# Experts: the first product with stationary weights, fetched per tile

**Trace summary.** The page is one execution under the profiler, slowest core; times in us unless marked ns, Lnnn a source line. Parts: engine busy times, 40 slices in busy tenths (PEclk is TensorE's granted clock), DMA queues, the critical chain, the costliest instruction groups (busy, mean ns, idle before and its releaser), DMA issues. The chain is left out here.

```text
span 2088.6 us, 28681 instructions
## 1 busy us (share of the span) xinstructions
PE 1784.9 (85%) x9483; PEld 1225.3 (59%) x9484; DVE 1029.3 (49%) x2020; ACT 668.1 (32%) x920; POOL 179.7 (9%) x239
## 2 busy tenths in 40 slices
PE   4999699999985599667999999999989619999991
PEld 3887466566555377445555555555556617777770
DVE  6664644464542122235567767866775412222223
ACT  5662222232321122111655655655561201111110
POOL 1000000000002200220000000000000062000045
PEclk9998665797865699857999999999996559999995
DMA  4450000000005111110000000000000951111123
GB/s 115 110 122 0 12 1 0 0 0 0 0 17 143 42 32 32 39 29 0 1 1 0 0 0 0 0 0 0 0 0 0 269 182 55 32 32 34 32 72 90
DMA packets 70370, 78.15 MB, mean 37 GB/s; under 512 B 6836, under 2 KB 59767, under 8 KB 70330
## 3 DMA queue, kind: packets, MB, share of 16 engines
q1 hardware_dynamic: 63420, 64.10, 11.4%
q0 software_dynamic: 6912, 13.58, 2.1%
HBM read 47.87 MB, written 29.79 MB: 37 GB/s over the span
## 5 line engine op out<-in xcount | busy, mean ns | idle before, releaser
L929 PE MATMUL a_ps_ring<-a_kmix,a_q_masked 102*92 102x368 f32 x768 | 253.7, 475 | 14.5 <-ACT a_kmix L1016 8.2
L1678 PE MATMUL ffn_ps_hid<-ffn_w,ffn_xt 96*128 (+1 forms) x632 | 226.5, 501 | 0.5 <-issue 0.5
L1728 ACT ACTIVATE ffn_hid<-ffn_ps_hid 128x768 f32<-128x768 f32 x79 | 64.1, 811 | 456.1 <-PE ffn_ps_hid L1678 456.1
L1089 DVE SCALAR_TENSOR_TENSOR a_mid<-a_maps,a_conv_wide,a_mid 92x368 f32<-92x368 f32 x336 | 200.9, 598 | 11.9
L1046 ACT ACTIVATE a_maps<-a_ps_ring 92x736 f32<-92x736 f32 x192 | 149.8, 780 | 118.0 <-PE a_ps_ring L929 118.0
L929 PEld LDWEIGHTS a_ps_ring<-a_kmix,a_q_masked 102*92 102x92 f32 x768 | 116.8, 159 | 118.4 <-issue 31.1
L1695 PE MATMUL ffn_ps_y<-ffn_w,ffn_hidT 128*128 x948 | 167.2, 326 | 2.5 <-DVE ffn_hidT L1740 2.5
L904 PE MATMUL a_ps_ring<-xT,a_kmixT 96*96 (+3 forms) x512 | 164.9, 474 | 0.0
L1678 PEld LDWEIGHTS ffn_ps_hid<-ffn_w,ffn_xt 96*128 96x128 f32 (+1 forms) x632 | 117.5, 196 | 68.6 <-issue 8.0
L1695 PEld LDWEIGHTS ffn_ps_y<-ffn_w,ffn_hidT 128*128 128x128 f32 x948 | 152.2, 190 | 3.5 <-issue 2.9
L1736 DVE COPY ffn_xt<-ffn_ps_x_turned 96x256 f32<-96x256 f32 x79 | 33.3, 421 | 214.1 <-PE ffn_ps_x_turned L1666 214.1
(11 more groups left out here) (237 smaller groups left out, 2640.5 us busy)
## 6 DMA issues: line engine op xcount, KB each, us to landing
x_half<-in_x SPq DMA_DIRECT2D x16, 1035.0 KB, 6.8
ffn_x_tile<-ffn_sorted_x SPq DMA_DIRECT2D x79, 96.0 KB, 1.9
ffn_sorted_y<-ffn_y SPq DMA_DIRECT2D x79, 96.0 KB, 1.6
ffn_sorted_x<-zeros SPq DMA_DIRECT2D x1, 5088.0 KB, 18.5
ffn_sorted_y<-zeros SPq DMA_DIRECT2D x1, 5088.0 KB, 21.1
ffn_w<-in_L_ffn_W SPq DMA_DIRECT2D x2, 2304.0 KB
ffn_w<-in_L_ffn_W SPq DMA_DIRECT2D x8, 576.0 KB
ffn_sorted_x<-zeros SPq DMA_DIRECT2D x1, 2496.0 KB, 10.3
```

The lines of the kernel that those rows point to most:

```text
L929: mm = pe.matmul(ring[job % 2][0:NN, j, 0:O1 * N], qm[:, p // 3, p % 3, b, :], kmix[:, p // 3, b, :, :], start=True, stop=True)
L1089: ins = dve.scalar_tensor_tensor(out=mid[p % 2][:, :, :], in0=m[:, :, o, :], scalar=const(p, W2 + o), in1=mid[p % 2][:, :, :], op0=ALU.mul ...
L1678: mm = pe.matmul(psH[s][:, half, 0:F // 2], xt[s][0:r, k, :], w1[k][0:r, :, :].rearrange("c e f -> c (e f)")[:, bass.ds(e * F + half * (F ...
L1728: act.activation(hid[s][:, :].rearrange("p (a f) -> p a f", a=2), psH[s][:, :, 0:F // 2], func).then_inc(h_kept[s], 1)
```

**Timings so far.**

| | us |
|---|---|
| median of 3 runs | 2070.62 |
| lowest, highest | 2070.58, 2086.08 |
| the profiled execution | 2090.36 |
| its span in the profile | 2088.6 |
| TensorE busy in the span | 1784.9 |
| VectorE, ScalarE busy | 1029.3, 668.1 |
| first product busy (632 passes) | 226.5 |
| second product busy (948 passes) | 167.2 |

**Computes.**

```python
# layer 0: E = 4, the best expert of each token
h = gelu(xt @ w1[e] + b1[e])        # 192 -> 768
y = h @ w2[e] + b2[e]               # 768 -> 192
# layer 1: E = 8, the two best, mixed by softmax weights
h = relu(x_flat @ W1[e] + b1[e]); y = h @ W2[e] + b2[e]
out = out + weights[:, e:e + 1] * y
```

**Modification.** The weights of the first product become the stationary operand, 128 of them at a time, and the turned rows stream, so the hidden values come out turned: `turn_hidden`, its PSUM and its copy by VectorE go. w1 and b1 are no longer kept in SBUF for all experts: the sync engine reads the tile's expert number and fetches that expert's w1 (two loads of 288 KB) and b1 (3 KB) into one of two slots, once the slot's former first product is done. b2 is broadcast to 128 partitions and added by VectorE as it copies y out of PSUM; the one-row product goes. ScalarE writes the hidden values straight to `hidT`, which now has two slots, as have the banks of turned rows and y.

```diff
-            w1 = [sb0(f"w1_{k}", [97, E, F]) for k in range(2)]
+            w1 = None
             w2 = sb0("w2", [128, E, FC, C])
-            b2 = sb0("b2", [1, E, C])
+            b2 = sb0("b2", [128, E, C])
...
-                for k in range(2):
-                    sp.dma_start(w1[k][0:CA, :, :], w1_d[:, CA * k:CA * k + CA, :].rearrange("e c f -> c e f")).then_inc(weights_in, 16)
-                sp.dma_start(w1[1][CA:CA + 1, :, :], b1_d.rearrange("(a e) f -> a e f", a=1)).then_inc(weights_in, 16)
                 for e in range(E):
                     sp.dma_start(w2[:, e, :, :], w2_d[e].rearrange("(q p) c -> p q c", p=128)).then_inc(weights_in, 16)
-                sp.dma_start(b2[:, :, :], b2_d.rearrange("(a e) c -> a e c", a=1)).then_inc(weights_in, 16)
+                sp.dma_start(b2[:, :, :], b2_d.partition_broadcast(128)).then_inc(weights_in, 16)
...
-            hid = [sb(f"hid{s}", [128, F]) for s in range(2)]
-            hidT = sb("hidT", [128, FC, 128])
+            hidT = [sb(f"hidT{s}", [128, FC, 128]) for s in range(2)]
+            w1_now = [[sb(f"w1_now{k}{s}", [97, F]) for s in range(2)] for k in range(2)]
             y = [sb(f"y{s}", [128, C]) for s in range(2)]
             wait_mark = sb("wait_mark", [128, 2, 8])
-            psX, psY = ps("x_turned", [128, 2, 256]), ps("y", [128, 2, 256])
+            psX = [ps(f"x_turned{s}", [128, 512]) for s in range(2)]
+            psY = [ps(f"y{s}", [128, 512]) for s in range(2)]
             psH = [ps(f"hid{s}", [128, 2, 512]) for s in range(2)]
-            psT = ps("hid_turned", [128, 2, 512])
...
+                def load_w1(n, s, ahead=0):
+                    e = sp.value_load(expert_of[0:1, bass.ds(n * 2 + s + ahead, 1)], min_val=0, max_val=E - 1)
+                    for k in range(2):
+                        sp.dma_start(w1_now[k][s][0:CA, :], w1_d.rearrange("e c f -> (e c) f")[bass.ds(e * C + CA * k, CA), :])\
+                          .then_inc(w1_in[s], 16)
+                    sp.dma_start(w1_now[1][s][CA:CA + 1, :], b1_d[bass.ds(e, 1), :]).then_inc(w1_in[s], 16)
...
+                def reload_w1(n, s):
+                    sp.wait_ge(h_done[s], n + 1)
+                    load_w1(n, s, 2)
 
                 for ahead in (0, 1):
                     load(0, ahead)
+                    load_w1(0, ahead)
                 for t in (0, 1):
                     reload(0, t)
                 with sp.Fori(0, BODY - 1) as i:
                     for s in range(2):
+                        reload_w1(i, s)
                         reload(i + 1, s)
                         store(i, s)
...
                 def first_product(n, s):
-                    e = expert(n, s)
-                    pe.wait_ge(x_kept[s], n + 1)
-                    for half in range(2):
+                    pe.wait_ge(w1_in[s], n * 48 + 48)
+                    pe.wait_ge(x_kept[s], n + 2)
+                    pe.wait_ge(h_kept[s], n + 1)
+                    for q in range(FC):
                         for k in range(2):
                             r = CA + k
-                            mm = pe.matmul(psH[s][:, half, 0:F // 2], xt[s][0:r, k, :],
-                                           w1[k][0:r, :, :].rearrange("c e f -> c (e f)")[:, bass.ds(e * F + half * (F // 2), F // 2)],
-                                           start=(k == 0), stop=(k == 1))
+                            mm = pe.matmul(psH[s][:, q // 3, 128 * (q % 3):128 * (q % 3) + 128],
+                                           w1_now[k][s][0:r, 128 * q:128 * q + 128],
+                                           xt[s][0:r, k, :], start=(k == 0), stop=(k == 1))
                     mm.then_inc(h_done[s], 1)
-
-                def turn_hidden(n, s):
-                    pe.wait_ge(h_kept[s], n + 1)
-                    for q in range(FC):
-                        mm = pe.transpose(psT[:, q // 3, 128 * (q % 3):128 * (q % 3) + 128], hid[s][:, 128 * q:128 * q + 128],
-                                          self.ident[:, :])
-                    mm.then_inc(t_done[s], 1)
 
                 def second_product(n, s):
                     e = expert(n, s)
-                    pe.wait_ge(y_kept[1 - s], n + 1 + s)
-                    pe.wait_ge(t_kept[s], n + 1)
+                    pe.wait_ge(h_kept[s], n + 2)
+                    pe.wait_ge(y_kept[s], n + 1)
                     for q in range(FC):
-                        pe.matmul(psY[:, s, 0:C], hidT[:, q, :],
-                                  w2[:, :, :, :].rearrange("p e q c -> p (e q c)")[:, bass.ds(e * (FC * C) + q * C, C)],
-                                  start=(q == 0), stop=False)
-                    pe.matmul(psY[:, s, 0:C], self.ones[0:1, 0:128], b2[:, :, :].rearrange("a e c -> a (e c)")[:, bass.ds(e * C, C)],
-                              start=False, stop=True).then_inc(y_done[s], 1)
-
-                pe.wait_ge(weights_in, 16 * (4 + E))
...
                 def step(n, s):
 
-
-                    turn_hidden(n, s)
                     first_product(n + s, 1 - s)
                     turn_x(n + 1, s)
                     second_product(n, s)
...
-                    act.activation(hid[s][:, :].rearrange("p (a f) -> p a f", a=2), psH[s][:, :, 0:F // 2], func).then_inc(h_kept[s], 1)
+                    act.wait_ge(y_done[s], n + 1)
+                    act.activation(hidT[s][:, :, :].rearrange("f (a q) p -> f a (q p)", a=2), psH[s][:, :, 0:F // 2], func)\
+                       .then_inc(h_kept[s], 1)
 
...
-                def keep_hidden(n, s):
-                    dve.wait_ge(t_done[s], n + 1)
-                    dve.tensor_copy(hidT[:, :, :].rearrange("f (a q) p -> f a (q p)", a=2), psT[:, :, 0:384]).then_inc(t_kept[s], 1)
+                    dve.tensor_copy(xt[s][0:CA, :, :], psX[s][0:CA, 0:256].rearrange("c (k p) -> c k p", k=2)).then_inc(x_kept[s], 1)
 
                 def keep_y(n, s):
-                    dve.wait_ge(y_done[s], n + 1)
+                    e = dve.value_load(expert_of[0:1, bass.ds(n * 2 + s, 1)], min_val=0, max_val=E - 1)
+                    dve.wait_ge(y_done[s], n + 2)
                     dve.wait_ge(y_out[s], n * 16 + 16)
-                    dve.tensor_copy(y[s][:, :], psY[:, s, 0:C]).then_inc(y_kept[s], 1)
-
+                    dve.tensor_tensor(y[s][:, :], psY[s][:, 0:C], b2[:, :, :].rearrange("p e c -> p (e c)")[:, bass.ds(e * C, C)],
+                                      ALU.add).then_inc(y_kept[s], 1)
```

More of the change, by code:

```diff
@@ L1278, in experts @@
                        (w1, w2, b2, w1_d, b1_d, w2_d, b2_d, weights_in))
-            self.run_experts(name, E, tiles, func, w1, w2, b2, expert_of, weights_in, sorted_x, sorted_y,
+            self.run_experts(name, E, tiles, func, w1_d, b1_d, w2, b2, expert_of, weights_in, sorted_x, sorted_y,
                              pos, early)
@@ L1561, in _, with run_experts @@
                     step(dve.tensor_scalar(gather_need[:, :], need_f[:, 0:2], 16.0, 16.0, ALU.mult, ALU.add))
-    def run_experts(self, name, E, tiles, func, w1, w2, b2, expert_of, weights_in, sorted_x, sorted_y, pos, early):
+    def run_experts(self, name, E, tiles, func, w1_d, b1_d, w2, b2, expert_of, weights_in, sorted_x, sorted_y, pos, early):
         nc = self.nc
@@ L1584, in run_experts @@
             x_kept = [sem(f"x_kept{s}") for s in range(2)]
+            w1_in = [sem(f"w1_in{s}") for s in range(2)]
             h_done = [sem(f"h_done{s}") for s in range(2)]
             h_kept = [sem(f"h_kept{s}") for s in range(2)]
-            t_done = [sem(f"t_done{s}") for s in range(2)]
-            t_kept = [sem(f"t_kept{s}") for s in range(2)]
             y_done = [sem(f"y_done{s}") for s in range(2)]
@@ L1627, in _ @@
                 for t in range(2 * BODY, tiles - 2):
+                    reload_w1(t // 2 - 1, t % 2)
                     reload(t // 2, t % 2)
@@ L1630, in _ @@
                 for t in range(tiles - 4, tiles):
+                    if t < tiles - 2:
+                        reload_w1(t // 2, t % 2)
                     store(t // 2, t % 2)
@@ L1664, in turn_x @@
                     pe.wait_ge(x_in[s], n * 16 + 16)
+                    pe.wait_ge(x_kept[s], n + 1)
                     for k in range(2):
-                        mm = pe.transpose(psX[0:CA, s, 128 * k:128 * k + 128], x_in_buf[s][:, CA * k:CA * k + CA], self.ident[:, :])
+                        mm = pe.transpose(psX[s][0:CA, 128 * k:128 * k + 128], x_in_buf[s][:, CA * k:CA * k + CA], self.ident[:, :])
                     mm.then_inc(x_turned[s], 1)
@@ L1701, in _ @@
-                pe.wait_ge(weights_in, 16 * (4 + E))
+                        mm = pe.matmul(psY[s][:, 0:C], hidT[s][:, q, :],
+                                       w2[:, :, :, :].rearrange("p e q c -> p (e q c)")[:, bass.ds(e * (FC * C) + q * C, C)],
+                                       start=(q == 0), stop=(q == FC - 1))
+                    mm.then_inc(y_done[s], 1)
+                pe.wait_ge(weights_in, 16 * (1 + E))
```

(24 more changed lines are left out.)

**Outcome.** Run time went up by 1.6%.

The changed kernel takes 2111.57 us (median of 4 runs, 2102.15 to 2117.85), the kernel before 2078.1 us beside it (2070.58 to 2086.08): a ratio of 1.0157, 95% interval 1.0091 to 1.0222. It is slower by 1.6%. The kernel before itself spreads (beside the experiments 2048.89 to 2091.3 us), and ratios count only the runs near a kernel's fastest, so they differ a little from quotients of medians. The profiled execution took 2109.73 us, that of the kernel before 2090.36 us: this pair is 19 us apart where the medians are 33.5 us apart, and the traces account for the smaller figure only.

A forecast was written before the change was run, and what follows sets the result against it. TensorE was taken to bound the expert-tile loop, with late weight fetches limiting the gain. From 2070.6 us, 14 us gained in the tiles and 7 us lost at layer starts gave 2063 us, range 2000 to 2122.

The forecast's parts named there:

- the direction forecast: Whole kernel: faster by over 1% at chance 0.37, within 1% at 0.31, slower by over 1% at 0.32.
- pauses for the weights: Expert-tile loop: TensorE waits for late weights, so tiles take 5.9 us each instead of about 5.0; 73 us in all.
- the tiles together: Loop over 79 expert tiles: 0.18 us gained per tile after waits for weights, 14 us in all.
- The saving on TensorE: Per tile, hidden-row turn (0.71 us) and bias product (0.51 us) go; step falls from 6.08 to about 5.0 us, 87 us.
- The lateness of the fetch: Sync engine's queue: weights for tile t+3, issued behind tile t's store, land 6.8 us after tile t's second product.
- The step that failed: Expert-tile loop: with one step of slack, two tiles take 6.8 + 5.0 = 11.8 us, 5.9 each.
- strongest way to slower: Expert-tile loop: pauses lower TensorE's granted clock to 0.75, step 6.75 us, kernel about 2130 us; no separate chance given.
- The later start of each layer: Start of both layers: each waits for a fetch instead of a row tile, about 3.5 us, 7 us lost.

**Why the prediction was wrong.**

The prediction was 2063 us, slightly faster than the 2070.6 us known then; the chip gave 2111.6 us against 2078.1, slower by 1.6%. That lies inside the range given, 2000 to 2122, but this range was wide enough for either direction, and the direction forecast was the wrong one. **The main cause: the sync engine issues each tile's weights behind the store of an earlier tile, so TensorE pauses 72 us in all for them, and after most of these pauses (27 of 41) it runs part of a step at 1.2 GHz, which costs another 55 us. Together 127 us, against 97 us that the new form of the product saves.** With the fetch moved ahead of the store and nothing else changed the kernel took 1980.9 us, 4.4% less than the kernel before.

The account, from the traces; the tiles' time runs from the first to the last finished tile of each of the two layers:

| | predicted, us | in the traces, us |
|---|---|---|
| saved by the new form (465.2 before - 368.3 with the early fetch) | -87 | -96.9 |
| pauses for the weights | +73 | +71.8 |
| low clock (495.1 - 368.3 - 71.8, the remainder) | 0 | +55.0 |
| the tiles together (465.2 to 495.1) | -14 | +29.9 |
| start of the two layers | +7 | -11.1 |

The remainder is borne out by TensorE's own busy time in these stretches, first in the changed kernel, then with the early fetch:

```profile
sum 495.10, PE 423.39 PEld 411.60 DVE 58.21 ACT 76.08 POOL 33.42; mean PE 211.70 PEld 205.80 DVE 29.11 ACT 38.04 POOL 16.71
sum 368.30, PE 367.53 PEld 366.96 DVE 58.23 ACT 76.05 POOL 32.70; mean PE 183.76 PEld 183.48 DVE 29.11 ACT 38.02 POOL 16.35
```

The trace holds 2870 passes of TensorE there in either kernel, and they take 55.9 us longer in the changed one. Its TensorE is idle for 71.7 us there, with the early fetch for 0.8 us.

Point by point:

- *The saving on TensorE* was predicted as 87 us, with a step of about 5.0 us. It is 96.9 us, and an undisturbed step takes 4.85 us. 24 passes of 128 columns, each with its own load of weights, take 2.84 us, as the prediction had worked out from the time between two passes when the hidden rows were turned.
- *The lateness of the fetch* was predicted at 6.8 us from the end of a second product to the arrival of the weights for the tile three further on. In the trace it is 6.74 us (1792.75, the end of the second product that began at 1790.26, to 1799.49). Two errors cancelled, which was luck: from the end of the store's issue to that of the weights it takes 1.28 us (0.85 in the step after), not 0.7, and the weights are there about 4.4 us after their issue, not 5.0. The pauses that follow amount in the prediction to 0.9 us per tile, or 87 - 14 = 73 us in all; the trace has 71.8 us.
- *The step that failed* is the next one: "Two tiles then take 6.8 + 5.0 = 11.8 us". It lets one step of two last until the late weights land and the other run at full speed, so it takes for granted that the step after a pause is as fast as one without. In the pair from 1792.59 us on, the step after the pause took 6.57 us, and the pair 13.47 us. The missing term is the granted clock: 1.00 in the pause, 0.85 and then 0.50 in the work after it. The prediction did name the low clock as its strongest way to slower, at a mean clock of 0.75 and 2130 us; the mechanism was that one, its size smaller (mean 0.91 from 1740 to 1920 us), and it should have stood in the sum. Where the clock stayed at 1.00 after a pause, the same kernel took what was predicted: the step behind the pause and the late step after it lasted 11.69 us together, from 1812.85 to 1824.54.

```profile
1812.85 2.92 PE L1691 MATMUL ffn_ps_hid<-ffn_xt,ffn_w_now 96*128 96x128 f32 x24 [1.77 <-DMA ffn_w_now<-in_L_ffn_b]
...
1824.54 4.54 PE L1691 MATMUL ffn_ps_hid<-ffn_xt,ffn_w_now 96*128 96x128 f32 x24 [1.75 <-DMA ffn_w_now<-in_L_ffn_b]
```

- *That the low clock is a cost of its own* was shown by adding work: with eight useless passes of TensorE before each first product the kernel took 2069.4 us instead of 2111.6. They cost 0.89 us per tile (an undisturbed step takes 5.74 us with them and 4.85 without), some 70 us in all. The pauses sank from 71.8 to 5.0 us, the clock stayed at 1.00, and the tiles took 47.3 us less. From 495.1 + 70 - 66.8 us one would expect 498 us; it was 447.8, so some 50 us were the clock's, near the 55 us of the table.
- *The bytes were innocent.* With all later fetches left out (each slot keeps its first tile's weights) the kernel took 1980.2 us, the same as with the fetch in time; 169 GB/s beside the tiles cost nothing that can be seen.
- *The later start of each layer*, put at 7 us lost, did not come: the first finished tile of the first layer came 5.5 us earlier than before, and the way from the last finished tile of the first layer to the first of the second was 5.6 us shorter. In the first layer the first row load was issued at 694.5 us instead of 697.8 (why was not followed up). The first product began at 700.8 instead of 702.0, so the fetch took back about 2 us of that. From there to the first y it took 10.2 us instead of 14.5; the turn and the copy of the hidden values are gone from this way.

What stays open: why the clock fell after 27 of the pauses and not after the other 14, and in which stretches the runs of one kernel differ from each other.

The Trainium skill, page "TensorE: Matmul & The Clock Gate", section "HAM oscillation — how this bites in real kernels", describes a kernel whose waits for DMA between bursts of products make the clock fall, so that each burst starts slow. This case's trace agrees in kind, with 41 pauses for the weights and a granted clock of 0.50 in the step that follows most of them, but not in detail: here the work after a pause starts at 1.00, and in the step shown it falls only 1.8 us later. The Trainium skill also says, in Part 1 of the same page, "The HAM clock gate", that the gate on TensorE's clock has two states, half and full. The trace agrees there: in quarters of a microsecond from 1797.5 to 1807.5 us it shows 1.00 or 0.50, but for the two in which the clock changes (0.51 and 0.66).

**What to carry to other kernels.**

The sync engine issues in the order of its program, so a prefetch that stands behind a store waits for what the store waits for. Put its issue right behind the event that frees the buffer, and count its slack from there; here that alone moved the kernel from 2111.6 to 1980.9 us. Where TensorE sets the time, look whether the step behind a pause is slower too, and price the pause with it; here 72 us of pauses cost 127 us. If the granted clock falls below 1.00 in a loop that ran at 1.00, filling the pauses with useless passes can tell how much of the loss is the clock's, as it did here.

**What the runs showed that was not expected.**

- The granted clock fell while TensorE was working again, not in the pause: in the step shown, 1.00 in the 1.9 us of the pause and 0.50 from 1.8 to 5.1 us after its end. Whoever looks only at the clock in the pause finds nothing.
- Pauses do not always bring it. After the pause of 1.77 us that ended at 1812.85 the first product took 2.92 us, after that of 1.75 us that ended at 1824.54 it took 4.54 us. Of the 41 first products behind a pause 27 took 3.7 us or more, the other 14 at most 2.94 us.
- Useless work made the kernel 42 us faster (2069.4 against 2111.6 us).
- Fetching 579 KB of weights for every tile, at 169 GB/s in all, cost no more than not fetching them (1980.9 and 1980.2 us).
